# FFN weights quantised in SBUF with one block per partition and placed by DMAs, instead of turned on PE

**Profile.** The page is one execution under the profiler, slowest core; times in us unless marked ns, Lnnn a source line. Parts: engine busy times, 40 slices in busy tenths (PEclk is TensorE's granted clock), DMA queues, the critical chain, the costliest instruction groups (busy, mean ns, idle before and its releaser), DMA issues.

```text
span 297.3 us, 3366 instructions; the slowest of 8 cores (279.0 to 297.3 us)
## 1 busy us (share of the span) xinstructions
PE 253.9 (85%) x1127; PEld 188.8 (64%) x1127; DVE 187.7 (63%) x348; ACT 117.8 (40%) x207; POOL 134.1 (45%) x113
## 2 busy tenths in 40 slices
PE   4768999999677979999869957989798999789874
PEld 1555778889645449999744423447466887567651
DVE  1043533443757675667784899756956799997641
ACT  2112633344333125333332223344656678437610
POOL 2760342224435103322458419323944698565810
PEclk9995555555795988888868876688868888889999
DMA  6999799311209000011011100469952365360000
GB/s 167 301 322 324 201 267 321 115 37 35 71 30 281 1 0 0 2 36 37 4 27 44 46 0 0 142 212 284 299 198 73 125 241 195 117 255 0 2 0 36
DMA packets 8720, 36.05 MB, mean 121 GB/s; under 512 B 1344, under 2 KB 3360, under 8 KB 6144
## 3 DMA queue, kind: packets, MB, share of 16 engines
q1 hardware_dynamic: 6304, 26.68, 28.2%
q0 software_dynamic: 2400, 9.16, 9.8%
HBM read 34.87 MB, written 0.97 MB: 121 GB/s over the span
## 4 chain that ended last, share of the span: by engine, by line
PE 52%; DVE 16%; issue 11%; POOL 10%; ACT 4%; DMA 3%; another core or an unknown queue 2%; SPq 0%; POOLq 0%; DVEq 0%; ACTq 0%
PE ps L432 15%; PE ps L457 6%; PE ps L502 5%; PE ps L442 5%; PE ps L427 5%; PE ps L476 5%; PE ps L516 4%; POOL wo_lo L356 4%; PE ps L691 3%; POOL AT L347 3%; DMA wkv<-in_wkv 3%; POOL weights L339 2%; PE ps L463 2%; POOL wq_lo L356 1%
## 5 line engine op out<-in xcount | busy, mean ns | idle before, releaser
L329 POOL TENSOR_TENSOR Q<-U,u_sc 128x512 f32<-128x512 f32 (+1 forms) x29 | 30.7, 1058 | 85.0 <-ACT U L748 85.0
L935 DVE TENSOR_REDUCE u_bm<-ps 128x32 f32<-128x512 f32 (+2 forms) x34 | 22.4, 657 | 25.2 <-PE ps L457 24.5
L748 ACT ACTIVATE U<-U 128x512 f32<-128x512 int32 (+1 forms) x29 | 18.3, 630 | 45.6 <-DVE U L952 45.6
L476 PE MATMUL ps<-ident,Q 128*128 128x128 f32 (+1 forms) x132 | 25.6, 328 | 3.7 <-DVE Q L960 2.2
L432 PE MATMUL ps<-AT,up_area 128*128 128x128 f32 (+1 forms) x176 | 25.4, 308 | 0.0
L476 PEld LDWEIGHTS ps<-ident,Q 128*128 128x128 f32 (+1 forms) x132 | 20.3, 171 | 7.7 <-DVE Q L960 3.0
L432 PEld LDWEIGHTS ps<-AT,up_area 128*128 128x128 f32 (+1 forms) x176 | 24.4, 220 | 0.0
L347 POOL TENSOR_TENSOR AT<-wkv,maskT 128x512 f32<-128x512 f32 x8 | 13.8, 1719 | 19.6 <-ACT wkv L886 19.6
L952 DVE TENSOR_TENSOR U<-ps,u_rs 128x512 int32<-128x512 f32 (+2 forms) x34 | 22.4, 659 | 0.0
L463 PE MATMUL ps<-idle 128*128 128x512 bf16 x36 | 16.8, 525 | 6.1 <-ACT down_area L760 4.1
L983 DVE TENSOR_REDUCE mx<-ps 128x4 f32<-128x512 f32 x8 | 5.5, 692 | 25.6 <-PE ps L502 25.6
(11 more groups left out here) (171 smaller groups left out, 564.8 us busy)
## 6 DMA issues: line engine op xcount, KB each, us to landing
attn_area<-in_wq SPq DMA_DIRECT2D x6, 1024.0 KB, 6.6
attn_area<-in_wo SPq DMA_DIRECT2D x6, 1024.0 KB, 6.8
down_area<-in_wq SPq DMA_DIRECT2D x3, 1024.0 KB, 7.0
down_area<-in_wo SPq DMA_DIRECT2D x3, 1024.0 KB, 6.1
kv_area<-in_wk SPq DMA_DIRECT2D x1, 2048.0 KB, 14.6
kv_area<-in_wv SPq DMA_DIRECT2D x1, 2048.0 KB, 22.3
wkv<-in_wkv SPq DMA_DIRECT2D x1, 512.0 KB, 7.7
h_transposed<-weights SPq DMA_DIRECT2D x2, 256.0 KB, 2.3
```

Source lines behind the costliest of these rows:

```text
L329: pool.tensor_tensor(blocks(Q[0:rows, n % NQ, 0:w]), blocks(U[0:rows, n % NV, 0:w]), bcast(usc[0:rows, n % NV, 0:w // BLK], BLK), ALU.mult ...
L476: last = pe.transpose(unit_out_bank[0:w, i * P:i * P + rows], Q[0:rows, n % NQ, at:at + w], ident[0:rows, 0:rows])
L935: dve.tensor_reduce(of_unit(n, ubm), blocks(bank), AX.X, ALU.max, apply_absolute_value=True).then_inc(S["unit_max"], 1)
```

**Timings so far.**

- time, median of 3 runs: 296.51 us (295.94 to 301.95)
- the profiled execution: span of its slowest core: 297.3 us (cores 279.0 to 297.3)
- PE busy: 253.9 us (85%)
- DVE busy: 187.7 us (63%)
- ACT busy: 117.8 us (40%)
- POOL busy: 134.1 us (45%)

**Computes.**

```python
def _int4_block_qdq(w):                       # blocks of 16 along the input features
    wb = w.reshape(out, C // 16, 16)
    s = jnp.maximum(jnp.max(jnp.abs(wb), axis=-1, keepdims=True) / 7.0, 1e-08)
    return (jnp.round(jnp.clip(wb / s, -8.0, 7.0)) * s).reshape(out, C)

A, g = _quant_act(layernorm(x), ri_in, 128)   # fp8 blocks of 16, last 128 features twice
Wg, Wu = _quant_w(w_gate, ri_in, 128), _quant_w(w_up, ri_in, 128)      # (1376, 512)
h = silu(A @ Wg.T * g) * (A @ Wu.T * g)
Am, gm = _quant_act(h, ri_mid, 128)
y = Am @ _quant_w(w_down, ri_mid, 128).T * gm                          # (512, 1376)
# layer 1, on the context: k = rope(ctx @ Wk), v = ctx @ Wv             # 512 x 1024 each
```

**Patch.** Gate and up are gathered so that partition 32 o + b holds block b of output group o: its 16 rows of 344 outputs each lie one behind the other in that partition. The maxima over a block, the scaling and the rounding are then done in place over the free dimension by VectorE, ScalarE and GpSimd, and DMAs from SBUF to SBUF place the rows where the products want them. w_down is gathered as before, laid out by blocks with DMAs, quantised, and placed with DMAs. The quantised activations are stored in the order of that placing. All turns of weights on PE go. Layer 1's K and V products run in slots 5 to 8 of attention 0's loop; wk1, wv1 and wo0 are loaded with no wait, and the buffer of wk1 and wv1 is the one that the placed gate and up take afterwards.

```diff
-UNITS = UPS + DOWNS
+OG = 4
+NG = I0 // OG            # 344
+EC = BLK // KC           # 4
+BR = [32, 32, 22]
+GU = [step for m in range(2) for step in
+      [("max", m, q) for q in range(QM)] + [("scale", m, 0)] + [("inverse", m, h) for h in range(2)]
+      + [("whole", m, c) for c in range(KC)] + [("back", m, c) for c in range(2, KC)]]
+DN = [(kind, r, 0) for r in (2, 1, 0) for kind in ("max", "scale", "inverse", "whole") + (("back",) if r != 1 else ())]
+QUAD_STEPS = [(0, 0), (0, 0), (0, 1), (1, 3), (3, 6), (6, 8), (8, 10), (10, 12), (12, 14), (14, 16)]
+AT_STEP = dict(o=16, y0=19, norm=20, guard=21, xg=23, a=23, hidden0=35)
+KEYS_AT, VALUES_AT = (5, 6), (7, 8)
 # sync
-                sp.wait_ge(S["up_loaded"], 16 * KC)
-                sp.dma_start(wo0, t["wo0"]).then_inc(S["wo0_loaded"], 16)
                 sp.dma_start(wk1, t["wk1"]).then_inc(S["wk1_loaded"], 16)
                 sp.dma_start(wv1, t["wv1"]).then_inc(S["wv1_loaded"], 16)
+                sp.dma_start(wo0, t["wo0"]).then_inc(S["wo0_loaded"], 16)
+                def place(m, first):
+                    sp.wait_ge(S["gu_back_pool" if first == 0 else "gu_back_dve"], 2 * (m + 1))
+                    for o in range(OG):
+                        for e in range(EC):
+                            sp.dma_start(Wup[e * 32:(e + 1) * 32, m, first:first + 2, o * NG:(o + 1) * NG],
+                                         WG[o * 32:(o + 1) * 32, first * EC + e:(first + 2) * EC:EC, m]).then_inc(gu_placed[m], 16)
+                def lay(r):
+                    for i in range(r * KC, min((r + 1) * KC, MT)):
+                        f, w = IT[i]
+                        to = i % KC * (P // BLK)
+                        for o in range(OG):
+                            sp.dma_start(WD[o * 32 + to:o * 32 + to + w // BLK, r], Wrows[0:w, i, o * ND:(o + 1) * ND]).then_inc(dn_laid[r], 16)
+                def place_down(r):
+                    sp.wait_ge(*((S["dn_back_pool"], 1) if r == 1 else (S["dn_back_dve"], 1 + (r == 0))))
+                    for o in range(OG):
+                        for e in range(EC):
+                            sp.dma_start(Wdown[e * BR[r]:(e + 1) * BR[r], r, :, o * ND:(o + 1) * ND],
+                                         WD[o * 32:o * 32 + BR[r], r, e:BLK:EC]).then_inc(dn_placed[r], 16)
+                sp.wait_ge(S["kp_psum"], 2)
+                sp.wait_ge(S["v1_psum"], 2)
+                place(0, 2)
+                place(0, 0)
+                place(1, 2)
+                place(1, 0)
+                sp.wait_ge(S["y0_psum"], 1)
+                for i in range(0, 2):
+                    load(i)
+                sp.wait_ge(gu_placed[0], GU_PLACED)
+                sp.wait_ge(gu_placed[1], GU_PLACED)
+                sp.wait_ge(S["rows_loaded"], 16 * MT)
+                for r in (2, 1, 0):
+                    lay(r)
+                for r in range(NR):
+                    sp.wait_ge(dn_laid[r], DN_LAID[r])
+                place_down(2)
+                place_down(1)
+                store(0)
+                place_down(0)
+                store(1)
+                store(2)
 # gpsimd
-                for k in range(KC):
-                    gather(Wup[:, 0, k], t["w_gate"], ri_in[:, k:k + 1], S["gate_loaded"])
+                for e in range(BLK):
+                    gather(WG[:, e].rearrange("p m n -> p (m n)"), t["w_gu"], index_in[:, e:e + 1], S["gu_loaded"])
 # tensor, attention 0
                 for n in range(QUADS + 2):
                     if n < QUADS:
                         scores(n)
-                    unit(n)
+                    keep_clock(idle_bank, IDLE_BY_QUAD)
+                    if n in KEYS_AT:
+                        keys(KEYS_AT.index(n))
+                    if n in VALUES_AT:
+                        values(VALUES_AT.index(n))
 # tensor, gate and up
+                pe.wait_ge(gu_placed[0], GU_PLACED)
+                for m, r in TILES:
+                    if (m, r) == (1, 0):
+                        pe.wait_ge(gu_placed[1], GU_PLACED)
+                    tile_product(m, r)
+                for c in reversed(range(len(sets))):
+                    gathered(c)
 # vector
-                for n in range(QUADS):
-                    greatest(n)
-                    unit(n, lambda: negated(n))
-                units(QUADS, DVE_AT["o"])
+                for n in range(QUADS + 2):
+                    if n < QUADS:
+                        greatest(n)
+                        negated(n)
+                    steps(*QUAD_STEPS[n])
...
+                steps(AT_STEP["a"], AT_STEP["hidden0"])
+                hidden(0)
+                steps(AT_STEP["hidden0"], len(STEPS))
+                hidden(1)
+                hidden(2)
+                greatest_hidden()
+                for c in reversed(range(len(sets))):
+                    quantised(c)
```

More of the change, by code:

```diff
@@ L77, in __call__ @@
         self.eng.wait_ge(self.sem, self.n)
-UPS = [("up", m, r) for c in range(0, MT, KC) for m in range(2) for r in range(c, min(c + KC, MT))]
-DOWNS = [("down", r, c) for c in range(len(IC)) for r in range(KC)]
-UNITS = UPS + DOWNS
-N_UP, N_UNITS = len(UPS), len(UNITS)
-LAG = 4
-BY_POOL_SET = 1
[L88 to L104, removed]
+OG = 4
+NG = I0 // OG
+EC = BLK // KC
+BR = [32, 32, 22]
+NR = len(BR)
+ND = D // OG
+QM = 4
+GU = [step for m in range(2) for step in
+      [("max", m, q) for q in range(QM)] + [("scale", m, 0)] + [("inverse", m, h) for h in range(2)]
+      + [("whole", m, c) for c in range(KC)] + [("back", m, c) for c in range(2, KC)]]
+DN = [(kind, r, 0) for r in (2, 1, 0) for kind in ("max", "scale", "inverse", "whole") + (("back",) if r != 1 else ())]
+N_GU = len(GU)
+STEPS = GU + DN
+TILES = [(m, r) for m, c in ((0, 0), (0, 1), (1, 0), (0, 2), (1, 1), (1, 2)) for r in range(c * KC, min((c + 1) * KC, MT))]
+BY_POOL_SET = 1
 def program(nc, t):
@@ L139, in program @@
         OT = sb("OT", [P, KC, P])
[L141 to L145, removed]
+        ri_in, first_in = sb("ri_in", [P, BLK], I32), sb("first_in", [P, 1], I32)
+        index_in, ri_mid = sb("index_in", [P, BLK], I32), sb("ri_mid", [P, MT], I32)
         pid, pidf = sb("pid", [P, KC], I32), sb("pidf", [P, KC])
         pick = sb("pick", [P, KC, D])
+        wbm, wsc, wrs = (sb("w_" + n, [P, 2, NG]) for n in ("bm", "sc", "rs"))
+        dbm, dsc, drs = (sb("d_" + n, [P, NR, ND]) for n in ("bm", "sc", "rs"))
         NBH = I0 // BLK
@@ L182, in program @@
         Wup = up_area[:].rearrange("p (m k n) -> p m k n", m=2, k=KC)
-        wk1 = kv1_area[:, 0:2 * SLOT].rearrange("p (k n) -> p k n", k=KC)
-        wv1 = kv1_area[:, 2 * SLOT:4 * SLOT].rearrange("p (k n) -> p k n", k=KC)
+        wk1 = up_area[:, 0:2 * SLOT].rearrange("p (k n) -> p k n", k=KC)
+        wv1 = up_area[:, 2 * SLOT:4 * SLOT].rearrange("p (k n) -> p k n", k=KC)
+        WG = raw_area[:].rearrange("p (e m n) -> p e m n", e=BLK, m=2)
+        WD = raw_area[:, 0:NR * BLK * ND].rearrange("p (r e n) -> p r e n", r=NR, e=BLK)
@@ L185, in program @@
+        VA, EA, A = (raw_area[:, NR * BLK * ND + i * I0:NR * BLK * ND + (i + 1) * I0] for i in range(3))
         parts = lambda name, n: [[sb(f"{name}_{part}{u}", [P, SLOT if n is None else n], F32R) for u in range(2)] for part in ("hi", "lo")]
-        WQ, WO, A1 = parts("wq1", None), parts("wo1", None), parts("a1", D)
+        WQ, A1 = parts("wq1", None), parts("a1", D)
         X1 = [sb("x1_" + part, [P, D], F32R) for part in ("hi", "lo")]
+        WO = [list(x) for x in zip(*[[sb(f"wo1_{part}{u}", [P, SLOT], F32R) for part in ("hi", "lo")] for u in range(2)])]
@@ L206, in program @@
         h_gathered, hq_ready = ([sem(f"{n}{c}") for c in range(len(IC))] for n in ("h_gathered", "hq_ready"))
-        slot_loaded = [sem(f"slot_loaded{i}") for i in range(len(LOADS))]
+        slot_loaded = [sem(f"slot_loaded{i}") for i in range(4)]
+        gu_placed = [sem(f"{n}_placed") for n in ("gate", "up")]
+        dn_laid, dn_placed = ([sem(f"down_{n}{r}") for r in range(NR)] for n in ("laid", "placed"))
         BANK = lambda i: ps[:, i, :]
@@ L277, in load, with store @@
                         sp.wait_ge(S["split_lo_pool"], before(i) + 1)
[L278 to L285, removed]
+                    sp.dma_start(by_k(slots[slot(i)]), t[kind][n]).then_inc(slot_loaded[slot(i)], 16)
+                def store(c):
+                    a, b = sets[c]
                     sp.wait_ge(S["h_ready"], c + 1)
@@ L371, in _ @@
                         deviation(0)
-                for k in range(KC):
-                    gather(Wup[:, 1, k], t["w_up"], ri_in[:, k:k + 1], S["up_loaded"])
-                    if k == 1:
+                    if e == 3:
                         pool.iota(pid[:], [[P, KC]], base=0, channel_multiplier=1).then_inc(S["pick_steps"], 1)
@@ L378, in _ @@
                 pool.wait_ge(S["ri_mid_loaded"], 16)
[L379 to L385, removed]
+                for m in range(MT):
+                    w = IT[m][1]
```

(106 more changed lines are left out.)

369 lines of the change are left out of this document (120 added, 249 removed).

**Forecast.** PE was taken to run the order of work where the change acts, with a serial chain replacing overlapped turns after the quantised x. The terms 12 + (28 - 33) + 17 gave +24 us on 296.5, so 320 us, 294 to 342.

**After the run.**

| | before | after |
|---|---|---|
| time, median | 299.23 us (295.94 to 308.10, 4 runs) | 375.97 us (374.46 to 378.12, 4 runs) |
| span of the slowest core in the profiled execution | 297.3 us | 374.6 us |
| PE / DVE / ACT / POOL busy | 253.9 / 187.7 / 117.8 / 134.1 us | 201.0 / 212.9 / 89.5 / 127.3 us |
| DMA packets | 8,720 | 26,118 |

What follows compares the result with a forecast made beforehand.

Steps and rivals of the forecast that it cites:

- The direction, slower: Whole kernel: slower, with a chance of 0.74, against 0.15 for faster and 0.11 for within 2%.
- both places: Attention 0's loop ends later, by 12 us; from the quantised x to the down product's end 105 us against 88.
- the price of a DMA: Laying and placing DMAs behind the quantised x: one DMA costs SyncE 0.43 us.
- h was to be stored 68 us after the quantised x: After the quantised x: a serial chain of VectorE passes, placing and laying DMAs stores h about 68 us later.
- The removed turns bring attention 0's loop nothing: Attention 0's loop: turns of about 15 us go, four K/V products of 14 to 27 us come; no gain by itself.
- The gathers come some 10 us late: Attention 0's loop: gate and up share DMA engines with 5 MB, arriving some 10 us after 31.4; loop ends at 88 us.
- From the loop's end to the quantised x 28 us instead of 33: Between attention 0's loop and the quantised x: shortened from 33 to 28 us, giving the quantised x at 116 us.
- The up weights are finished, placed and landed in 5 + 14 + 2 us: After the quantised x: three VectorE passes and 32 placing DMAs for the up weights, 5 + 14 + 2 us.
- w_down's laying takes 19 us and its placing 21: Before h is stored: 44 laying DMAs, 19 us, gate w_down's passes; 48 placing DMAs, 21 us, share h's store queue.
- From the last store of h to the end of the down product some 37 us: After h is stored: gather, rounding and down product end some 37 us later.
- VectorE's passes over 1,376 and 2,048 elements: VectorE passes in the chain after the quantised x: 1.8 and 2.7 us, by the 678 ns for 512 elements.
- The way it would come out the other way: Near 275 us if gathers land on time, dense products lift PE's clock, placing hides behind VectorE; PE's 50 us of turns leave.

**Why the prediction was wrong.**

The main cause of the measured outcome (299.2 us to 376.0) is that the rearranging of weights by many small DMAs, one behind the other, stands on the path: 32 that place the up weights, 44 that lay w_down out by blocks, and 48 that place it. From the quantised x to the end of the down product the kernel takes 141.5 us instead of 87.8, 53.7 of the 77.3 us that the profiled spans differ by. With w_down's laying and placing DMAs alone left out it took 333.4 us, 42.6 less; with half of those DMAs issued by ScalarE instead of SyncE, 344.7 us, 31.3 less. The second part, 22.4 us, is that attention 0's loop ends late: the gathers of gate and up share the DMA engines with 5 MB of loads, and on the die of the slowest core a wait of unknown cause stands in the same place.

The direction, slower, was forecast, and so were both places. The time, 320 us with a range up to 342, was 56 us short. The step that failed most is the price of a DMA: 0.43 us of the issuing queue's time, read from a plain load. With it h was to be stored 68 us after the quantised x (the terms themselves add up to 61); it was stored after 101.4 us (131.0 to 232.4). By the steps of the sum:

- The removed turns bring attention 0's loop nothing, since K's and V's products take their place. Right. With the 5 MB loaded behind the gathers the loop's output was normalised at 77.7 us on a core of one die, against 76.3 us before. The four products took 5.3 and three times 3.6 us there, 16.1 us in all, within the 14 to 27 us that were counted.
- The gathers come some 10 us late through 5 MB of other loads, and the loop ends at 88 us. The cause was right, its size too small. On the four cores of one die VectorE's first maximum, held up by the gathers alone, began at 48.5 to 50.6 us, some 18 us behind the 31.4 us of before, and on one of them the loop's output came at 91.3 us. Loading those 5 MB behind the gathers gave that die 9 to 15 us back, though the whole kernel, set by the other die, got no faster (377.2 us). The other die has the slowest core, and there it was 98.7 us, with ScalarE and VectorE waiting at the start for PE's results until 44.5 us, a wait that no step of the prediction had, and that no run explains.
- From the loop's end to the quantised x 28 us instead of 33. It was 32.3: VectorE's passes over the up weights took the room of the turns. Between the two moments VectorE runs a maximum, two inverses and three scaling passes over them, one of which took 4.49 us instead of 1.58 while GpSimd worked on the same weights; the output product took 6.43 us against 3.45, at a granted clock of 0.58 from 101 to 108 us.
- The up weights are finished, placed and landed in 5 + 14 + 2 us. Measured: 4.5 + 20.0 + 2.7 us. The 0.43 us per DMA was read from a load of whole rows; a placing DMA takes SyncE 0.59 us, and 0.63 from one to the next. This term of the sum was mis-sized by 6 us, by taking the time of one kind of DMA for another.
- w_down's laying takes 19 us and its placing 21. Here most of the error lies: they took 38.2 and 36 us up to the last store, 34 us more. The laying was priced by the issuing engine alone, but a second issuing queue brought it from 38.2 to 32.9 us only, with the last DMA landing 9.4 us after its issue: the DMA engines' time for it counts as well. Which property of these DMAs costs them that time was not isolated. The placing was bound by SyncE as forecast, at 0.63 us per DMA of 64 KB and 0.85 per DMA of 44 KB from one to the next (half of the bytes in the same DMAs changed nothing), where 0.43 had been put in.
- From the last store of h to the end of the down product some 37 us. Measured: 272.5 - 232.4 = 40 us. Near.
- VectorE's passes over 1,376 and 2,048 elements, by the 678 ns for 512: 1.8 and 2.7 us. Scaling 1,376 elements took 1.58 us by its median and 2,048 took 2.29, less than that; the maxima took 2.47 and 3.58 us, more. The maxima alone are 19.5 + 10.8 us.
- The way it would come out the other way, with the placing hidden behind VectorE and PE's turns leaving the path: the turns did leave PE (253.9 to 201.0 us busy), and PE then waited. From 196 to 232 us it was busy for half a microsecond.

The Trainium skill, *DMA: Bandwidth & Descriptors*, section "Anatomy of one DMA — SWDGE (gpsimd) path", gives for a DMA that GpSimd issues about 50 ns of dispatch and some 2.0 us of fixed cost, most of it completion. All of the DMAs above are issued by SyncE or ScalarE, so its figures are no price for them. This trace has the price: a DMA of 86 KB lands 2.1 us after its issue, but it holds SyncE for 0.59 us, and those of only 44 KB hold it for 0.81 us, and here that is what counts.

**What to carry to other kernels.**

Before a transposition or a turn is given to DMAs, count the DMAs that stand one behind the other on the path, and price each by the queue's timeline for a DMA of the same shape, not by a plain load: here 0.6 to 0.8 us each, for 124 of them. Look at the DMA engines' share in the stretch: a low share with a busy issuing queue is a reason to try fewer DMAs or a second queue, not a proof. Where a second queue raised the share from 0.60 to 0.90 (w_down's placing) the time fell from 36 to 19 us, where it stayed (0.57 to 0.60, w_down's laying) the second queue took only 5 of 38 us off. And look at what stands behind such a train in its queue: here the last store of h went out 22 us after VectorE had written it, behind sixteen placing DMAs. No run tried that store ahead of them.

**What the runs showed of the hardware.**

- Issuing on two queues nearly halved a train's time where the issuing bound it: w_down's placing up to the last store went from 36 to 19.3 us. While the up weights were placed from two queues, the engines reached a share of 1.06 and 226 GB/s, in pieces of 1,376 bytes. This agrees with *Trainium Kernel Development and Optimization* in the Trainium skill, section "Key Constraints": several issuing engines share the same 16 DMA engines and save only the issuing time.
- A laying DMA with 8 destination partitions moved at a share of 0.57, one with 4 at 0.26, in nearly the same time. The Trainium skill, *DMA: Bandwidth & Descriptors*, section "Why a DMA increments its semaphore by 16 and not by 1", has a DMA run on the largest number of engines, up to 16, that divides the slowest dimension on both sides: 8 and 4 here. The shares are near the 0.50 and 0.25 that this would give. No run changed the number of partitions alone.
- A DMA's time on the issuing queue did not follow its bytes: w_down's placing DMAs of 64 KB held SyncE for 0.59 us by the median, those of 44 KB, over 22 partitions instead of 32, for 0.81.
- A VectorE instruction on 4 elements per partition took 3.00 us while GpSimd worked on 1,376, and ended with it; without GpSimd at work the same instruction took 0.17 us. The timeline of the kernel after:

```profile
77.04 3.08 POOL L383 TENSOR_TENSOR raw_area<-raw_area,w_sc 128x1376 f32<-128x1376 f32 x1 [38.47 <-ACT raw_area L754]
77.16 3.00 DVE L967 TENSOR_SCALAR negm<-mx 128x4 f32<-128x4 f32 x1
```

  It happened twice in the loop, and each time the softmax of a quad waited behind it. The Trainium skill, *SBUF — State Buffer*, section "Who interferes with whom", says that GpSimd shares a pair of ports with those VectorE instructions that need a second one, and that whoever comes first holds it for its whole instruction. These rows agree.
- Results of PE were taken up by ScalarE and VectorE up to 28 us after the trace has them as ended, on cores of one die and in every version of the changed kernel. ScalarE's wait there was 12 to 31 us long, on the four cores of that die; in the kernel before it was 6.2 to 6.8 us. It was not found out why.
